# Attention with a subset mask: block pairs in a mixed order, one shift and one sum for each pair

## The diff under test

- Block j (below 64) and block j+64 now lie side by side, j+64 having half the columns of j, in the order of the list `MIX`, so each unit has blocks of both halves.
- The subtraction of the maxima and the sum of the denominators take such a pair as three equal rows in one instruction (`trios`). The shift terms stand in three half-banks of the ring, the third a copy of the first; the sums in three half-banks of `den3`, the third added to the first at the end. All denominators are summed on GpSimd.
- The maxima stay one instruction for each piece, in a single accumulator, `red`.
- Value products of blocks below 64 that have bit 5 go to a bank of their own (`side_sums`), not split by the top query bit, and VectorE adds that bank to `n_t` before the last sum.
- The feed-forward part gets other banks, and the denominator products, reciprocals and residual steps stand two units later, some of VectorE's steps in the second stage later still.

```diff
-def packing(js):
...
+MIX = [32, 21, 53, 31, 63, 15, 23, 22, 26, 44, 56, 17, 39, 48, 51, 40, 52, 50, 3, 49, 38, 5, 13, 10, 60, 9, 58, 36, 35, 41,
+       6, 42, 25, 33, 19, 20, 54, 34, 46, 18, 28, 12, 61, 24, 7, 14, 11, 47, 2, 37, 62, 4, 55, 57, 27, 16, 29, 59, 30, 8,
+       45, 43, 1]
 def placement():
-    out, col = [], 0
-    for js in (range(BLOCKS // 2), range(BLOCKS // 2, BLOCKS)):
-        col = (col + HALF - 1) // HALF * HALF
-        for j in packing(js):
-            out.append((j, col, block_cols(j)))
-            col += block_cols(j)
+    half = BLOCKS // 2
+    assert sorted(MIX) == list(range(1, half))
+    out, col = [(0, 0, block_cols(0)), (half, block_cols(0), block_cols(half))], 3 * HALF
+    for j in MIX:
+        n = block_cols(j)
+        while n > HALF - col % HALF or n // 2 > HALF - (col + n) % HALF:
+            col += HALF - col % HALF
+        out += [(j, col, n), (j + half, col + n, n // 2)]
+        col += n + n // 2
     return out, col
...
+def trios(j):
+    def runs(held):
+        out = []
+        for k in range(BITS - 2, -1, -1):
+            kind = "fix" if (j >> k & 1 or k in held) else "free"
+            val = held.get(k, 0)
+            if out and out[-1][0] == kind and kind == "free":
+                out[-1][1] += 1
+            elif out and out[-1][0] == kind:
+                out[-1] = [kind, out[-1][1] + 1, out[-1][2] * 2 + val]
+            else:
+                out.append([kind, 1, val])
+        return out
+    def split(held):
+        rs = runs(held)
+        strides = sum(r[0] == "free" for r in rs) - (rs[-1][0] == "free") + (rs[0][0] != "free")
+        if strides <= 2:
+            off = sum(LO << sum(1 for q in range(k) if not j >> q & 1) for k, v in held.items() if v)
+            yield off, LO << sum(r[1] for r in rs if r[0] == "free"), rs
+            return
+        top = max(k for k in range(BITS - 1) if not j >> k & 1 and k not in held)
+        yield from split({**held, top: 0})
+        yield from split({**held, top: 1})
+    yield from split({})
...
+def view_rows(ap, rs):
+    if rs[0][0] == "free":
+        wide = [["free", 0, 0]] + rs[1:]
+        names = [f"r{q}" for q in range(len(rs))]
+        sizes = {f"r{q}": (3 << r[1] if q == 0 else 1 << r[1]) for q, r in enumerate(rs)}
+        index = [slice(None) if r[0] == "free" else r[2] for r in wide]
+    else:
+        names = ["c"] + [f"r{q}" for q in range(len(rs))]
+        sizes = {"c": 3, **{f"r{q}": 1 << r[1] for q, r in enumerate(rs)}}
+        index = [slice(None)] + [slice(None) if r[0] == "free" else r[2] for r in rs]
+    v = ap.rearrange("p (" + " ".join(names) + " l) -> p " + " ".join(names) + " l", l=LO, **sizes)
+    return v[tuple([slice(None)] + index + [slice(None)])]
+def view_trio(ap, row, off, n, rs):
+    free = [(f"r{q}", 1 << r[1]) for q, r in enumerate(rs) if r[0] == "free"]
+    if rs[0][0] == "free":
+        free[0] = (free[0][0], 3 * free[0][1])
+        names = " ".join(k for k, _ in free)
+        return ap.rearrange(f"p ({names} l) -> p {names} l", l=LO, **dict(free))
+    part = ap.rearrange("p (c n) -> p c n", c=3)[:, :, off:off + n]
+    names = " ".join(k for k, _ in free)
+    return part.rearrange(f"p c ({names} l) -> p c {names} l", l=LO, **dict(free))
...
+def side_bank(j):
+    if j < BLOCKS // 2 and j >> 5 & 1:
+        return j & 31
+    return None
+SIDE = [j for j in PV_ORDER if side_bank(j) is not None]
+MAIN = [j for j in PV_ORDER if side_bank(j) is None]
+MAIN_LOW = [j for j in MAIN if j < BLOCKS // 2]
...
+        shift3 = ring.rearrange("p a n -> p (a n)")[:, 0:3 * HALF]
+        score = sb("score", [128, SUNITS * UNIT])
         h_in = sb("h_in", [128, SEQ])
-        q_t = sb("q_t", [128, SEQ])
+        den3 = sb("den3", [128, 3 * HALF])
+        q_t = den3[:, 0:SEQ]
...
-        MAX_STEPS = NMAX + 4
-        UPPER = sum(p[1] >= GAP[1] for p in MAXP)
-        SMALL = 32
-        LOWP = [p for p in MAXP if p[1] < GAP[1] or p[3] <= SMALL]
-        HIGHP = [p for p in MAXP if p[1] >= GAP[1] and p[3] > SMALL]
-        LOW_READ, HIGH_READ = ([sum(q <= u for q, *_ in part) if any(q == u for q, *_ in part) else 0
-                                for u in range(SUNITS)] for part in (LOWP, HIGHP))
-        MASK_AFTER = 13
-        UPPER_MASKED = sum(u <= MASK_AFTER for u, *_ in MAXP) + 2
-        DEN_AFTER, SPREAD_AFTER = 0, 2
-        REC_AFTER, NORM_ATT_AFTER = 0, 2
-        PE_SLOT = {4: ["project0"], 6: ["mean0"], 8: ["var0"]}
-        DVE_SLOT = {4: ["add_att"], 6: ["centre0"], 8: ["norm0"]}
-        ACT_SLOT = {6: ["square0"], 8: ["log0", "rstd0"], 9: ["affine0"]}
+        MAX_STEPS = NMAX + 2
+        START_OF = {j: col for j, col, _ in PLACE}
+        PAIRS = [(START_OF[j], n // 2, off, k, rs) for j, _, n in PLACE if 0 < j < BLOCKS // 2 for off, k, rs in trios(j)]
+        FIRST_UNITS = [(0, 0), (1, 1)]
+        PAIR_UNITS = FIRST_UNITS + [(c // UNIT, max(col for j, col, _ in PLACE if col < c + 3 * r) // UNIT)
+                                    for c, r, _, _, _ in PAIRS]
+        NDEN = len(PAIR_UNITS) + 1
+        DEN_READ = [1 + max(k for k, (a, z) in enumerate(PAIR_UNITS) if a <= u <= z) for u in range(SUNITS)]
+        SHIFTED_AFTER = {k: [u for u in range(SUNITS) if DEN_READ[u] == k + 1] for k in range(len(PAIR_UNITS))}
+        UPPER_MASKED = NMAX + 1
+        DEN_AFTER, SPREAD_AFTER = 2, 4
+        REC_AFTER, NORM_ATT_AFTER = 2, 4
+        PE_SLOT = {6: ["project0"], 8: ["mean0"], 10: ["var0"]}
+        DVE_SLOT = {6: ["add_att"], 8: ["centre0"], 10: ["norm0"]}
+        ACT_SLOT = {8: ["square0"], 10: ["log0", "rstd0"], 11: ["affine0"]}
...
-        ACT_EXP_SLOT = {3: ["gelu10"], 6: ["gelu11"], 11: ["square2"], 13: ["log2", "rstd2"], 16: ["affine2"]}
-        DVE_EXP_SLOT = {1: ["add_ffn0"], 8: ["add_ffn1"], 11: ["centre2"], 15: ["norm2"]}
+        ACT_EXP_SLOT = {3: ["gelu10"], 6: ["gelu11"], 12: ["square2"], 14: ["log2", "rstd2"], 16: ["affine2"]}
+        DVE_EXP_SLOT = {1: ["add_ffn0"], 13: ["add_ffn1"], 15: ["centre2"], 17: ["norm2"]}
         ETOK_AFTER, KEV_AFTER = 2, 17
         K_AFTER, Q_AFTER, V_AFTER = 12, 14, 16
-        NORM_BANKS = {0: acc, 2: ring[:, 1, :]}
-        UP_BANKS = ((acc, ring[:, 1, :]), (red, red))
-        DOWN_BANKS = (ring[:, 1, 0:HALF], ring[:, 1, HALF:UNIT])
+        DENSE = (ring[:, 1, HALF:UNIT], red[:, HALF:SEQ])
+        NORM_BANKS = {0: (acc[:, 0:HALF], acc[:, HALF:SEQ]), 2: DENSE}
+        UP_BANKS = (((acc[:, 0:HALF], acc[:, HALF:SEQ]), (ring[:, 1, 0:HALF], ring[:, 1, HALF:UNIT])), (DENSE, DENSE))
+        DOWN_BANKS = DENSE
+        side_sums = red[:, 0:HALF]
...
                         pe.wait_ge(s_gelu, i * 2 * FCH + FCH * t + 2 * p)
                     if t and not p:
+                        pe.wait_ge(s_lin, i * ITER_LN + 3)
                         pe.wait_ge(s_e0, min(i + 2, ITERS))
                     for c in range(2):
-                        mm(UP_BANKS[t][p][:, c * HALF:(c + 1) * HALF], w1[:, 2 * p + c, :], att[:, t * HALF:(t + 1) * HALF],
+                        mm(UP_BANKS[t][p][c], w1[:, 2 * p + c, :], att[:, t * HALF:(t + 1) * HALF],
...
-                pe.wait_ge(s_den, i * len(LOWP) + len(LOWP))
-                pe.wait_ge(s_dend, i * (len(HIGHP) + 1) + len(HIGHP) + 1)
+                pe.wait_ge(s_den, i * NDEN + NDEN)
                 pe.wait_ge(s_fin, ONE + i * 2 + 1)
...
-                pe.wait_ge(s_max, it * MAX_STEPS + UPPER_MASKED)
-                pe.wait_ge(s_free, ONE + it * SUNITS + SUNITS - 1)
-                for cols in TILE_COLS[4:]:
-                    last = nc.tensor.transpose(ring[:, 0, cols], q_t[:, cols], ident[:])
-                last.then_inc(s_rtr, 1)
                 if with_tail:
                     tail(it - 1, "up00")
                 pe.wait_ge(s_free, ONE + it * SUNITS + SUNITS)
                 if with_tail:
                     tail(it - 1, "up01")
+                pe.wait_ge(s_max, it * MAX_STEPS + UPPER_MASKED)
+                for cols in TILE_COLS[4:]:
+                    last = nc.tensor.transpose(ring[:, 0, cols], q_t[:, cols], ident[:])
+                last.then_inc(s_rtr, 1)
                 pe.wait_ge(s_max, it * MAX_STEPS + MAX_STEPS)
...
                 pe.wait_ge(s_vx, it * 256 + 256)
+                pe.wait_ge(s_e0, it + 1)
                 for u in range(SUNITS):
                     pe.wait_ge(s_exp, it * SUNITS + u + 1)
                     pe.sem_inc(s_past, 1)
                     for j, col, nj in ORDER[u]:
+                        apart = side_bank(j)
+                        if apart is not None:
+                            for off, n, rs in pieces(apart, nj, nbits=BITS - 1):
+                                for p in DIAGONAL:
+                                    last = mm(view_queries(side_sums[p, :], rs), vd[p, :, j],
+                                              view_block(score[p, col + off:col + off + n], rs),
```

(192 more changed lines are left out.)

2 lines of the change are left out of this document (removed).

## The program it belongs to

```python
# x: (4, 1024, 128); L, D, H, HID = 6, 128, 16, 512; HD = 8
smask = (i & j == 0)                      # queries i, keys j in 0..1023
h = layernorm(x) * (1 + ca) + sa + pos_encoding
for each of 6 layers:
    q, k, v = h @ Wq + bq, h @ Wk + bk, h @ Wv + bv        # 16 heads of 8
    scores = einsum('bhqd,bhkd->bhqk', q, k) / sqrt(8) * smask
    a = softmax(scores)                   # a masked score is 0, not -inf
    att = einsum('bhqk,bhkd->bhqd', a, v) @ Wo + bo
    h = ln(h + att)
    h = ln(h + gelu(h @ W1 + b1) @ W2 + b2)
x = x + ga * ln(h)
x = x + gb * moe(layernorm(x) * (1 + cb) + sb)             # 16 experts, top 4, and a shared one
```

## The kernel as it stood

| | |
|---|---|
| median of three runs | 3269.25 us (3266.34 to 3269.29) |
| the profiled execution: its own time, its span | 3271.56 us, 3269.8 us |
| TensorE matmul busy | 2899.8 us (89%) |
| VectorE busy | 2453.0 us (75%) |
| ScalarE busy | 1884.5 us (58%) |
| GpSimd busy | 1464.7 us (45%) |
| chain that ended last | PE 55%, DVE 26%, ACT 10%, issue 8% |

### Its profile

The page is one execution under the profiler, slowest core; times in us unless marked ns, Lnnn a source line. Parts: engine busy times, 40 slices in busy tenths (PEclk is TensorE's granted clock), DMA queues, the critical chain, the costliest instruction groups (busy, mean ns, idle before and its releaser), DMA issues.

```text
span 3269.8 us, 155211 instructions
## 1 busy us (share of the span) xinstructions
PE 2899.8 (89%) x67324; PEld 1905.3 (58%) x67324; DVE 2453.0 (75%) x8607; ACT 1884.5 (58%) x2133; POOL 1464.7 (45%) x2621
## 2 busy tenths in 40 slices
PE   5789998989999998899999899899899989864998
PEld 3656666666665665666666566566666656622333
DVE  3878788778788787878878878787787887826444
ACT  5455665666675665566566566556666656543222
POOL 2545544643753654464374365446437436500000
PEclk8899999999999999999999999999999999976999
DMA  3001001101100100110110110011011011020000
GB/s 111 4 24 45 30 18 45 45 3 45 45 20 28 45 30 18 45 35 14 45 45 10 38 45 24 25 45 36 12 45 45 10 38 36 24 82 0 7 10 10
DMA packets 54544, 105.00 MB, mean 32 GB/s; under 512 B 6768, under 2 KB 34800, under 8 KB 53920
## 3 DMA queue, kind: packets, MB, share of 16 engines
q1 hardware_dynamic: 50464, 82.98, 7.4%
q10 hardware_dynamic: 3456, 12.58, 1.4%
HBM read 66.18 MB, written 29.36 MB: 29 GB/s over the span
## 4 chain that ended last, share of the span: by engine, by line
PE 55%; DVE 26%; ACT 10%; issue 8%; POOL 1%; DMA 1%; SPq 0%; DVEq 0%; POOLq 0%; ACTq 0%
PE acc L662 19%; PE ring L621 12%; DVE red L1042 10%; PE ring L573 5%; DVE red L1110 4%; ACT score L864 4%; PE red L567 3%; DVE score L1082 2%; PE ring L584 2%; PE acc L749 2%; PE ring L738 2%; PE ring L739 2%; PE acc L601 1%; ACT L767 1%; PE ring L513 1%
## 5 line engine op out<-in xcount | busy, mean ns | idle before, releaser
L1289 POOL TENSOR_TENSOR q_t<-q_t,score 128x32 f32<-128x32 f32 (+5 forms) x2304 | 998.8, 434 | 180.5
L621 PE MATMUL ring<-big 32*32 32x64 f32 (+5 forms) x26688 | 870.2, 283 | 105.8 <-ACT score L864 65.9
L662 PEld LDWEIGHTS acc<-score,big 32*32 32x32 f32 x37440 | 774.8, 135 | 303.1 <-issue 247.5
L662 PE MATMUL acc<-score,big 32*32 32x128 f32 (+6 forms) x37440 | 904.3, 248 | 43.0 <-issue 40.9
L1042 DVE TENSOR_TENSOR red<-red,score 128x32 f32<-128x32 f32 (+5 forms) x2520 | 759.5, 301 | 156.0 <-ACT score L864 84.6
L621 PEld LDWEIGHTS ring<-big 32*32 32x32 f32 x26688 | 631.0, 135 | 364.8 <-issue 313.0
L864 ACT ACTIVATE score<-ring 128x1024 f32<-128x1024 f32 (+3 forms) x456 | 420.0, 938 | 494.6 <-PE ring L621 494.3
L1082 DVE TENSOR_TENSOR score<-ring,score 128x64 f32<-128x64 f32 (+6 forms) x3312 | 662.5, 274 | 0.8
L884 ACT ACTIVATE score<-score 128x1024 f32<-128x1024 f32 (+3 forms) x456 | 430.3, 969 | 274.5 <-DVE score L1082 264.4
L1274 POOL TENSOR_TENSOR n_t<-big,n_t 128x1024 f32<-128x1024 f32 x24 | 56.9, 2371 | 943.1 <-ACT n_t L879 943.1
L1264 POOL TENSOR_TENSOR big<-big 128x512 f32<-128x512 f32 x240 | 301.8, 1258 | 267.5 <-DMA v_scratch<-big 250.6
(11 more groups left out here) (194 smaller groups left out, 2853.3 us busy)
## 6 DMA issues: line engine op xcount, KB each, us to landing
wb_s<-in_wb SPq DMA_DIRECT2D x24, 581.0 KB, 4.8
h_in<-h_scratch SPq DMA_DIRECT2D x24, 512.0 KB, 3.6
v_scratch<-big SPq DMA_DIRECT2D x24, 512.0 KB, 2.7
big<-v_scratch SPq DMA_DIRECT2D x384, 32.0 KB
res<-h_scratch SPq DMA_DIRECT2D x24, 512.0 KB, 3.6
h_scratch<-att ACTq DMA_DIRECT2D x24, 512.0 KB, 3.3
wa_s<-in_wa SPq DMA_DIRECT2D x24, 193.5 KB, 2.4
score<-in_x_t SPq DMA_DIRECT2D x8, 512.0 KB, 6.2
```

Of the source, the lines that this page charges most:

```text
L621: last = mm(view_block(dst[p, c:c + n], rs), kd[p, :, j], view_queries(qry[p, :], rs), start=True, stop=True)
L662: last = mm(view_queries(acc[p, :], rs), vd[p, :, j], view_block(score[p, col + off:col + off + n], rs), start=(j == 0), stop=(j == LAST_H ...
L1289: P.tensor_tensor(r, r, s, ALU.add).then_inc(s_den, 1)
```

## Expected

VectorE's chain of maxima was taken to bound the first stage, TensorE the second. Plus 4 to 6 us there and minus 1.5 for value products made about plus 4.5 us x 24 = 108 us: 3375 us, range 3230 to 3440.

## On the chip

The edit cost 5.7% of the run time.

The changed kernel takes 3455.78 us (median of four, 3452.77 to 3460.94) against 3267.8 us for the kernel before (here the median of four runs): a ratio of 1.057, interval 1.0553 to 1.0587. It is 188 us slower, or 7.8 us in each of 24 iterations, and lies above the range that was forecast.

The account below looks back on a forecast made before the run.

Parts of the forecast that it names:

- The sum: Whole iteration: first stage plus 4 to 6 us, value products minus 1.5, together about plus 4.5 us x 24 = 108 us.
- The maxima on VectorE: First stage, upper half: 65 pieces in one accumulator take 19 us instead of 12.3, plus 7; merge 0.7 and copy 0.4 go.
- Idle time to be filled: First stage: some of VectorE's idling may be filled; no separate size given.
- The start of the product stage: Denominator products leave it, minus 1.9 us, but reciprocals that stood in that gap cost VectorE about 1.6 us.
- The clock: TensorE's clock after its wait for VectorE: the prediction has no term for it.
- The value products: Second stage, TensorE: 31 of some 390 groups of four go, columns unchanged; at most 3 us saved, 1.5 taken.
- The bound of 3 us: Most that fewer value products could save per iteration, from 37.7 us of work and 31 of some 390 groups.
- Shift and denominators: Second stage: VectorE saves some 4 us on shift, 12 on high denominators, covered by TensorE; GpSimd's denominators end before their reader.
- The other side of the forecast: Evenly mixed units let VectorE run without idling, and value products save the full 3 us: 3215 us; faster given 0.2.

## Review

### Why the prediction was right on the direction and too low on the size

**Cause.** The kernel became slower because all maxima of an iteration go one behind the other into one accumulator. Done alone in the kernel before, this cost 191 us (3458.69 for 3267.37 us); undone alone in the changed kernel, it gave back 196 us (3260.02 for 3455.78 us). The whole change cost 188 us.

**The sum.** The forecast added 4.5 us an iteration. That is the top of its plus 4 to 6 us for the product stage (scores and maxima), less 1.5 us for the value products; the middle would have given 3.5 us. Measured were 7.8 us. Of the forecast, 5.9 us were the single accumulator and minus 1.4 us all the rest. In the runs the accumulator cost 8.0 us alone in the old kernel and 8.2 us in the changed one, and all the rest together came to minus 0.3 us. Two steps failed in the same direction: the lower clock behind TensorE's wait for VectorE was put at nothing and cost 1.5 us, and the mixed order with its later steps stood in the sum at about nothing, where it took back some 3 us (an estimate, worked out below). A third failed the other way: the value products gained 3.3 us where 1.5 were taken, which hid part of the miss.

**The maxima on VectorE: right mechanism, right price.** The forecast read from dependent pieces that one costs about 0.18 us plus 1.2 ns a column, took 7 us for the loss of the overlap in the upper half (the pieces of blocks from 64 on), and subtracted 1.1 us for the merge and the copy that go. With the one accumulator alone in the old order the upper half went from 13.3 to 20.3 us, as means over 24 iterations, and the product stage grew by 6.3 us. In the mixed order the same step was worth 6.7 us of that stage.

**Idle time to be filled: wrong.** The forecast allowed that VectorE's idle time would be filled and the stage start earlier. VectorE was busy for 47.7 us of the 56 us from 990.7 to 1046.7 before the change. Counting only gaps above 0.1 us, it waited for 6.1 us in each product stage before and for 7.3 us in the changed kernel, mostly for ScalarE's copies of the scores (5.2 and 5.4 us). Even with two accumulators in the mixed order the product stage takes 58.0 us, for 56.8 us before.

**The start of the product stage: wrong.** The denominator products were to leave the first units and save 1.9 us. They did leave, but the mixed order puts 20 pieces into the third unit (160 matmul instructions on TensorE, at 8 a piece), so its scores come late, and the reciprocals now stand inside the maxima. In the rows below, brackets give VectorE's idle time and what it waited for. VectorE at the start of an iteration of the changed kernel:

```profile
1187.73 1.43 DVE L1093 TENSOR_TENSOR red<-red,score 128x512 f32<-128x512 f32 x2 [0.71 <-ACT score L920]
1190.40 5.01 DVE L1093 TENSOR_TENSOR red<-red,score 128x256 f32<-128x256 f32 x20 [1.24 <-ACT score L920]
1195.32 0.28 DVE L1166 TENSOR_TENSOR m_tok<-acc,e_tok 128x128 f32<-128x128 f32 x1
1195.63 0.95 DVE L1168 RECIPROCAL m_tok<-m_tok 128x128 f32<-128x128 f32 x1
1196.62 1.06 DVE L1170 COPY den<-m_tok 128x1024 f32<-128x1024 f32 x1
1197.60 2.55 DVE L1093 TENSOR_TENSOR red<-red,score 128x128 f32<-128x128 f32 x8
```

VectorE's run of maxima begins 7.5 us after the value products end (1182.90 to 1190.40), against 6.9 us in the kernel before (1106.32 to 1113.26). Two pieces of 512 columns are done by then, which the old order had still before it, but so were its reciprocals, and here 2.3 us of them (1195.32 to 1197.60) are still in the way. The 1.9 us were not saved.

**The clock: left out.** The forecast put nothing for what TensorE's wait for VectorE does to TensorE. It waits 4.7 us an iteration before the transposes of the maxima (112.7 us in all), its granted clock falls to 0.50, and the transposes and the down projection of the feed-forward part behind them run slowly: the projection takes 798 ns a matmul for 599. With the single accumulator alone in the old order the second stage, which holds most of this, grew by 1.5 us an iteration (60.3 to 61.8 us), 36 us in all; this is the missing term. In the changed kernel, taking the single accumulator out again shortened that stage by 1.6 us. With spare matmuls in the hole the changed kernel gained 24 us, so about this much at least is the clock's. The Trainium skill, "TensorE: Matmul & The Clock Gate", section "What's actually happening", says the gate has two states, 1.2 GHz for an idle engine and 2.4 GHz for a busy one; the trace agrees, with 1.00 ahead of the hole and 0.50 behind it.

**The value products: right sign, half the size.** The products of blocks below 64 that have bit 5 go to a bank of their own unsplit, so 31 groups of products an iteration go. The forecast set these 31 against "some 390 groups of four". The matmul instructions fall from 37,440 to 31,488, 248 an iteration; 31 groups are thus eight instructions each, and 31 of 195, twice the share that was assumed. Put back into the common bank, with nothing else changed, these products cost 79 us (3535.02 for 3455.78 us), 3.3 us an iteration for 1.5 forecast. The bound of 3 us was too low: with 31 of 195 the same sum gives 6 us.

**Shift and denominators: right.** With its copy of the shift terms, the shift takes 24.4 us an iteration for 27.6 us, so 3.2 us less where some 4 were forecast, and VectorE is rid of the high denominators. Neither shows as a shorter second stage: with two accumulators the mixed kernel's second stage takes 1.7 us less than before (58.6 for 60.3 us), and the separate bank alone is worth 2.8 us of it. GpSimd ended 5.3 us after the value products (1188.2 us), just before TensorE came to the denominators after the third unit (1189.17 us). TensorE waited for them for 16.4 us in the whole execution, 5.1 us in the first iteration and 11.3 us behind the last one.

**The other side of the forecast** (evenly mixed units let VectorE run without idling, 3215 us) did not come. With two accumulators the mixed kernel takes 3260.02 us, and no difference from the kernel before can be told. The separate bank gives it 79 us (measured beside one accumulator). If it is worth as much beside two, the rest of the change, the mixed order with its later steps and pairs, takes back about 79 - 7 = 72 us or 3 us an iteration, an estimate. Which of its parts does so was not isolated; the reciprocals between the maxima and the crowded third unit are what the trace offers, not shown as causes.

### What to carry to other kernels

Count a chain of small VectorE operations from start to start, not by length: two independent chains in turn cost 0.13 us for 32 columns where one chain costs 0.23 us. Over 33 pieces that gave 3.8 us (6.4 for 10.2 us), for a copy of 0.4 us and a merge of 0.7 us. Price a chain from its own rows: here that was right to a few tenths of a us. What it sets off elsewhere was not in the forecast. When a change lets TensorE run dry on the path, add the lower clock behind the hole to the bill, here 1.5 us an iteration. To learn which of many edits made a kernel slower, put the suspect alone into the old kernel and take it alone out of the new one: here 191 and 196 us left nothing for the others.

### What the runs showed of the hardware

Two VectorE operations that do not depend on each other overlapped here though each is short: pieces of 180 to 200 ns started 130 ns apart, and dependent ones about 230 ns apart. The Trainium skill, "VectorE: DVE Perf Modes", section "The DRAIN you can't avoid", says that the next operation does not start until the pipe has emptied, and adds that one which is not held starts earlier. The trace shows the second for the independent pieces. The section also finds that a semaphore behind each of eight copies costs nothing against one behind the last; no run here leaves the semaphores out, and what these runs show is that 196 us were gained when part of the pieces no longer had to wait for the piece right ahead. Behind the holes shown above, of 4.6 and 6.5 us, the granted clock was 0.50, and it was 1.00 ahead of them. Spare matmuls of 3.6 us in the hole delayed the fall of TensorE's clock but did not prevent it: the clock was 0.65 in the stretch behind the transposes, and only 24 us came back.
